# Cross-attention on eight cores: scores made twice, with mask and maximum in the contraction, in units of four per step

## What was changed

The scores are made twice, in units of one j: two heads (112 columns), four units a step, 64 in all. K of a step is evicted whole to k_hi and k_lo. Twelve DMAs copy it, 32 rows at a time, to kk, so that rows 0 to 95 of unit j hold the high, low and high part of its two heads; row 96 holds the mask bias, rows 97 and 98 hold -1. The queries are laid out to match in qt, with 1 in row 96.

First score_rows makes the scores with the queries on the partitions, 112 x 1500 in three banks. VectorE takes their maximum by rows, and makes a high and a low part of it. TensorE turns the three columns (ones, high, low) into rows 96 to 98, and ScalarE copies them to qt. Then score_keys makes the scores again, with the keys on the partitions and 99 rows in the contraction, so that mask and maximum are already in the sum, and ScalarE takes the exponential from PSUM into a ring of six units. The units of step t-1 run while step t is projected, and the product with V one step later.

GpSimd sums the chunks of each unit as a tree. The low parts of the context go to VectorE, but for three pieces of the first batch. The order of V and K projections, of the first loads and of the end changes with this.

```diff
-        s_buf = sb("s_buf", [P, 2, NCH, HW])
-        k_a = sb("k_a", [P, S], F32R)
-        k_b = sb("k_b", [P, S], F32R)
+        kk = sb("kk", [P, NJ, S], F32R)          # NJ = 4
+        k_hi = sb("k_hi", [P, S], F32R)
+        k_lo = sb("k_lo", [P, S], F32R)
+        p_ring = sb("p_ring", [P, NPR, NCH, PW])  # NPR = 6, NCH = 12, PW = 112
...
+            def load_keys(t, j):                  # sync
+                sp.wait_ge(k_lo_ready, (t + 1) * NQ)
+                if t:
+                    sp.wait_ge(keys_done, ((t - 1) * NJ + j + 1) * NSH)
+                if t % NG == 0 and t:
+                    mask_row(t // NG, j)
+                rows = slice(32 * j, 32 * j + 32)
+                sp.dma_start(kk[0:32, j].bitcast(F32), k_hi[rows].bitcast(F32)).then_inc(kk_loaded[j], 16)
+                sp.dma_start(kk[32:64, j].bitcast(F32), k_lo[rows].bitcast(F32)).then_inc(kk_loaded[j], 16)
+                sp.dma_start(kk[64:96, j].bitcast(F32), k_hi[rows].bitcast(F32)).then_inc(kk_loaded[j], 16)
...
-            def scores(t):                        # tensor
-                for c in range(NCH):
...
-                    for s, kk in enumerate((k_a, k_b)):
-                        w = kk[:, c * SC:(c + 1) * SC]
-                        o = bank[0:SC, s * HALF:(s + 1) * HALF]
-                        nc.tensor.matmul(o, w, qd_hi[:, g % 2, s], start=True, stop=False)
-                        mm = nc.tensor.matmul(o, w, qd_lo[:, g % 2, s], start=False, stop=True)
...
+            def score_rows(u):
+                t, j = divmod(u, NJ)
+                pe.wait_ge(kk_loaded[j], 48 * (t + 1))
...
+                if u:
+                    pe.wait_ge(max_row_ready, u)
+                q = qt[0:KR + 1, t % 2, j].rearrange("p h l -> p (h l)")
+                for c in range(NQ):
+                    mm = nc.tensor.matmul(ps_rows[0:PW, c, 0:SQ], q, kk[0:KR + 1, j, c * SQ:(c + 1) * SQ],
+                                          start=True, stop=True)
+                mm.then_inc(rows_done, 1)
+            def turn_max(u):
+                pe.wait_ge(max_ready, u + 1)
+                nc.tensor.matmul(ps_rows[KR:KR + 3, 0, 0:PW], m3[0:PW, u % 2], ident[0:PW, 0:PW],
+                                 start=True, stop=True, skip_group_check=True).then_inc(max_turned, 1)
+            def score_keys(u, i):
+                t, j = divmod(u, NJ)
+                n = u * NSH + i
+                if i == 0:
+                    pe.wait_ge(max_row_ready, u + 1)
+                if n >= 2:
+                    pe.wait_ge(exp_done, n - 1)
+                q = qt[0:KR + 3, t % 2, j].rearrange("p h l -> p (h l)")
+                for c in range(SH):
+                    at = (i * SH + c) * SC
+                    mm = nc.tensor.matmul(ps_keys[n % 2][0:SC, c * PW:(c + 1) * PW], kk[0:KR + 3, j, at:at + SC], q,
+                                          start=True, stop=True)
+                mm.then_inc(keys_done, 1)
...
+            for t in range(2, LAST):              # tensor
+                u = (t - 1) * NJ
+                score_rows(u)
+                project_k(t, 0)
+                turn_max(u)
+                project_k(t, 1, range(0, 1))
+                score_keys(u, 0)
+                score_keys(u, 1)
+                project_k(t, 1, range(1, 2))
+                score_keys(u, 2)
+                project_k(t, 1, range(2, 3))
+                score_rows(u + 1)
+                project_k(t, 1, range(3, 4))
+                times_v(t - 2)
+                denominators(t - 2)
+                turn_max(u + 1)
...
+                score_rows(u + 3)
+                project_v(t, 12, 19)
+                turn_max(u + 3)
+                project_v(t, 19, 21)
+                score_keys(u + 3, 0)
+                score_keys(u + 3, 1)
+                project_v(t, 21, 23)
+                score_keys(u + 3, 2)
+                project_v(t, 23, 24)
...
+            def evict_k_hi(t, q):                 # scalar
+                act.wait_ge(kproj_done, t * NQ + q + 1)
+                if t and q == 0:
+                    for j in range(NJ):
+                        act.wait_ge(kk_loaded[j], 48 * t)
+                nc.scalar.activation(k_hi[:, q * SQ:(q + 1) * SQ], part_bank(t, "k", q)[:, 0:SQ], ACT.Identity,
+                                     bias=bk_sb[:, g:g + 1]).then_inc(k_hi_ready, 1)
+            def evict_max(u):
+                act.wait_ge(max_turned, u + 1)
+                nc.scalar.copy(qt[KR:KR + 3, t % 2, j], ps_rows[KR:KR + 3, 0, 0:PW].rearrange(
+                    "p (h l) -> p h l", h=2)).then_inc(max_row_ready, 1)
+            def exps(u):
...
+                for i in range(NSH):
+                    n = u * NSH + i
+                    act.wait_ge(keys_done, n + 1)
+                    nc.scalar.activation(p_ring[0:SC, u % NPR, i * SH:(i + 1) * SH],
+                                         ps_keys[n % 2][0:SC, 0:SH * PW].rearrange("p (c n) -> p c n", c=SH),
+                                         ACT.Exp).then_inc(exp_done, 1)
+            for t in range(2, LAST):
...
+                evict_max(u)
+                evict_k_hi(t, 0)
+                exps(u)
+                if ahead:
+                    split_hi(b + 1, 0)
+                evict_k_hi(t, 1)
+                if ahead:
+                    split_hi(b + 1, 1)
+                evict_max(u + 1)
+                exps(u + 1)
...
+            def row_max(u):                       # vector
+                m = m_raw[0:PW, u % 2:u % 2 + 1]
+                hi = m3[0:PW, u % 2, 1:2]
+                dve.wait_ge(rows_done, u + 1)
+                nc.vector.tensor_reduce(m, ps_rows[0:PW, :, 0:SQ], AX.XY, ALU.max).then_inc(raw_max_ready, 1)
+                dve.wait_ge(raw_max_ready, u + 1)
+                nc.vector.tensor_scalar(hi.bitcast(F32R), m, FLOOR, None, ALU.max).then_inc(max_hi_ready, 1)
+                dve.wait_ge(max_hi_ready, u + 1)
+                nc.vector.scalar_tensor_tensor(out=m3[0:PW, u % 2, 2:3], in0=m, scalar=FLOOR, in1=hi,
+                                               op0=ALU.max, op1=ALU.subtract).then_inc(max_ready, 1)
+            for t in range(2, T):
...
+                row_max(u)
+                if g == 0:
+                    split_lo(b, 5)
+                evict_k_lo(t, 0)
+                row_max(u + 1)
+                evict_k_lo(t, 1)
+                if ahead:
+                    split_lo(b + 1, 0)
+                    split_lo(b + 1, 1)
+                if t < LAST:
+                    normalise(t - 2)
+                row_max(u + 2)
+                evict_k_lo(t, 2)
...
+            def chunk_sum(u):                     # gpsimd
+                part = p_ring[0:SC, u % NPR]
+                acc = p_tree[0:SC]
+                pool.wait_ge(exp_done, (u + 1) * NSH)
...
+                nc.gpsimd.tensor_tensor(acc, part[:, 0:6], part[:, 6:12], ALU.add).then_inc(tree_step, 1)
...
+                nc.gpsimd.tensor_tensor(acc[:, 0:3], acc[:, 0:3], acc[:, 3:6], ALU.add).then_inc(tree_step, 1)
...
+                nc.gpsimd.tensor_tensor(acc[:, 0], acc[:, 0], acc[:, 1], ALU.add).then_inc(tree_step, 1)
...
+                nc.gpsimd.tensor_tensor(p_sum[0:SC, t % 2, j], acc[:, 0], acc[:, 2], ALU.add).then_inc(sum_ready, 1)
```

More of the change, by code:

```diff
@@ L37 @@
 SQ = S // NQ
-CQ = NCH // NQ
+NV = 3
 NR = 3
-NV = 3
 DH = D // 2
-HW = HG * L
-HALF = HW // 2
+NJ = 4
 PW = 2 * L
+HW = NJ * PW
 NX = B * L
@@ L47 @@
 TR = NX // NT
+SH = 4
+NSH = NCH // SH
+NPR = 6
+KR = 96
 EPS = 1e-5
@@ L269, in load_piece, with load_queries @@
                     sp.wait_ge(c_hi_ready, before * NP + j + 1)
[L270 to L273, removed]
+                    sp.wait_ge(*low_split(before, j))
                 sp.dma_start(raw[:, i % NR], ctxT[b, i]).then_inc(raw_loaded[i % NR], 16)
[L276 to L279, removed]
+            def load_queries(b):
+                if b:
+                    sp.wait_ge(qt_ready, b * NG)
+                for j in range(NJ):
+                    for s, half in enumerate((0, 0, 1)):
+                        sp.dma_start(q32[32 * s:32 * s + 32, :, j],
+                                     q_nat[32 * j:32 * j + 32, half, :, b].bitcast(F32)).then_inc(q32_loaded, 16)
@@ new lines, in _ @@
+            sp.wait_ge(consts_set, 1)
+            sp.dma_start(kk[100:100 + B, 0].bitcast(F32), mask_bias).then_inc(mask_loaded, 16)
+            for j in range(NJ):
+                sp.dma_start(kk[KR:KR + 1, j].bitcast(F32), mask_bias[0:1]).then_inc(mask_row_loaded[j], 16)
+            sp.wait_ge(q_lo_ready, NG)
+            load_queries(0)
+            sp.wait_ge(mask_loaded, 32)
+            for j in range(NJ):
+                load_keys(0, j)
+            for i in range(NR):
+                load_piece(1, i)
@@ new lines, in project_q, with project_k @@
+                    mm.then_inc(qproj_done, 1)
+            def project_k(t, q, steps=range(KT)):
+                b, g = divmod(t, NG)
+                if steps[0] == 0:
```

(178 more changed lines are left out.)

787 lines of the change are left out of this document (328 added, 459 removed).

## The program it belongs to

```python
# x: 32 x 56 x 512, context: 32 x 1500 x 512, 32 heads of 16, all f32
Q = (x @ Wq.T + bq).reshape(B, L, NH, HD)
K = (context @ Wk.T + bk).reshape(B, Vn, NH, HD)
Vv = (context @ Wv.T + bv).reshape(B, Vn, NH, HD)
scores = jnp.einsum('blhd,bvhd->bhlv', Q, K) / np.sqrt(HD)
scores = jnp.where((mask != 0)[:, None, None, :], scores, -jnp.inf)
attn = jax.nn.softmax(scores, axis=-1)
ctx = jnp.einsum('bhlv,bvhd->blhd', attn, Vv).reshape(B, L, H)
x = x + ctx @ Wo.T + bo
out = (x - mean(x)) / sqrt(var(x) + 1e-5) * ln_g + ln_b
```

## The kernel as it stood

| kernel before | |
|---|---|
| median of three runs | 553.66 us |
| profiled execution, slowest core | 553.5 us (cores 541.1 to 553.5) |
| TensorE matmuls, busy | 474.0 us, 86% |
| VectorE | 456.1 us, 82% |
| ScalarE | 289.4 us, 52% |
| GpSimd | 306.9 us, 55% |
| granted TensorE clock, by core | 0.918 to 0.936 of full |
| chain that ended last | VectorE 46%, TensorE 35%, ScalarE 7% |

### Profiler output for the unedited kernel

How to read it: one execution, slowest core, us unless ns; L and a number is a source line. 1 busy time by engine, 2 the same in 40 slices (tenths; PEclk the granted TensorE clock), 3 DMA queues, 4 the chain that set the end, 5 groups by cost and what they waited for, 6 DMA issues and landing times.

```text
span 553.5 us, 10329 instructions; the slowest of 8 cores (541.1 to 553.5 us)
## 1 busy us (share of the span) xinstructions
PE 474.0 (86%) x4392; PEld 419.4 (76%) x4392; DVE 456.1 (82%) x463; ACT 289.4 (52%) x385; POOL 306.9 (55%) x186
## 2 busy tenths in 40 slices
PE   5789979789787998979798898988968898989693
PEld 5579959669676987968688796967957796977661
DVE  0758887996898787887898888889788889788876
ACT  1765636639255472747536282745816374463442
POOL 0353185852969181873696374584496738180451
PEclk9799979979799998988988998988979999998987
DMA  8640000031200000013200000003020000000201
GB/s 234 220 149 2 1 0 1 2 112 38 74 1 1 2 2 1 1 45 106 75 0 3 0 2 1 1 2 112 1 95 1 1 1 1 1 1 1 69 7 34
DMA packets 6863, 19.39 MB, mean 35 GB/s; under 512 B 866, under 2 KB 1506, under 8 KB 6690
## 3 DMA queue, kind: packets, MB, share of 16 engines
q1 hardware_dynamic: 6818, 18.75, 10.9%
HBM read 18.28 MB, written 0.46 MB: 34 GB/s over the span
## 4 chain that ended last, share of the span: by engine, by line
DVE 46%; PE 35%; ACT 7%; issue 6%; DMA 2%; SPq 1%; POOL 1%; DVEq 0%; POOLq 0%
DVE mx_sb L692 20%; DVE s_buf_sb L734 8%; ACT s_buf_sb L528 5%; PE ps_score L385 4%; PE ps_k L340 4%; PE ps_k L341 4%; PE ps_k L342 4%; PE ps_score L386 4%; PE ps_v L361 3%; DVE k_b_sb L672 3%; PE ps_v L362 3%; PE ps_v L363 3%; PE ps_max L395 2%; DVE mx_one_sb L708 2%; PE ps_o L427 2%
## 5 line engine op out<-in xcount | busy, mean ns | idle before, releaser
L881 POOL TENSOR_TENSOR p_two_sb<-s_buf_sb,p_two_sb 125x896 f32<-125x896 f32 x60 | 145.8, 2430 | 44.3 <-ACT s_buf_sb L528 37.5
L692 DVE TENSOR_TENSOR mx_sb<-s_buf_sb,mx_sb 125x896 f32<-125x896 f32 x64 | 118.3, 1848 | 4.9
L340 PE MATMUL ps_k<-c_hi_sb,wk_hi_sb 128*128 128x500 f32 x184 | 83.5, 454 | 34.5 <-DVE k_b_sb L672 30.2
L528 ACT ACTIVATE s_buf_sb<-s_buf_sb 125x1792 f32<-125x1792 f32 x48 | 81.7, 1702 | 56.3 <-DVE s_buf_sb L734 56.2
L361 PE MATMUL ps_v<-wv_hi_sb,c_hi_sb 128*125 128x256 f32 x368 | 106.1, 288 | 0.0
L362 PE MATMUL ps_v<-wv_lo_sb,c_hi_sb 128*125 128x256 f32 x368 | 105.7, 287 | 0.0
L363 PE MATMUL ps_v<-wv_hi_sb,c_lo_sb 128*125 128x256 f32 x368 | 105.2, 286 | 0.0
L734 DVE TENSOR_TENSOR s_buf_sb<-s_buf_sb,ps_max 125x1792 f32<-125x1792 f32 x45 | 89.5, 2016 | 9.0 <-PE ps_max L405 8.8
L520 ACT ACTIVATE k_a_sb<-ps_k,const_sb 64x500 fp32r<-64x500 f32 x46 | 30.8, 670 | 120.6 <-PE ps_k L342 120.3
L881 POOL TENSOR_TENSOR p_two_sb<-s_buf_sb 125x896 f32<-125x896 f32 x15 | 34.2, 2282 | 102.4 <-ACT s_buf_sb L528 102.2
L547 ACT ACTIVATE s_buf_sb<-ps_score,mask_bias_sb 125x448 f32<-125x448 f32 x144 | 81.8, 633 | 9.3 <-PE ps_score L386 7.9
(11 more groups left out here) (108 smaller groups left out, 886.6 us busy)
## 6 DMA issues: line engine op xcount, KB each, us to landing
raw_sb<-ctxT SPq DMA_DIRECT2D x24, 500.0 KB, 4.1
s_buf_sb<-wqT SPq DMA_DIRECT2D x4, 256.0 KB, 4.9
s_buf_sb<-wkT SPq DMA_DIRECT2D x4, 256.0 KB, 8.6
s_buf_sb<-wvT SPq DMA_DIRECT2D x2, 512.0 KB, 8.5
wo_out_sb<-woT SPq DMA_DIRECT2D x1, 1024.0 KB, 4.8
s_buf_sb<-xT SPq DMA_DIRECT2D x4, 112.0 KB, 6.4
y_sb<-x_rows SPq DMA_DIRECT2D x1, 448.0 KB, 4.1
out<-y_sb SPq DMA_DIRECT2D x2, 224.0 KB, 2.4
```

The costliest lines, as they stand in the source:

```text
L340: nc.tensor.matmul(bank, wk_hi[:, k, cols], c_hi[:, k, keys], start=(k == 0), stop=False)
L528: nc.scalar.activation(part, part, ACT.Exp).then_inc(exp_done, 1)
L692: nc.vector.tensor_tensor(acc, part[:, 2 * i + 2:2 * i + 4], acc if i else part[:, 0:2], ALU.max).then_inc(max_step, 1)
L881: nc.gpsimd.tensor_tensor(acc, part[:, 2 * i + 2:2 * i + 4], acc if i else part[:, 0:2], ALU.add).then_inc(sum_step, 1)
```

## Expected

Steps were taken as bound by a ring between TensorE and VectorE. 33.6 - 4 - 1.5 + 1 + 1.8 = 30.9 us a step, 36 us less overall, gave 553.7 - 36 = 518 us, range 492 to 548.

## Timing with the edit

About level: a run takes 0.48% more time than it did.

The changed kernel takes 554.97 us (median, 554.45 to 557.23), against 553.21 us for the kernel before in the same runs. The ratio is 1.0048, with a 95% interval of 1.0031 to 1.0066: slower by half a per cent. The forecast was 518 us. Ratios compare executions in the faster of the chip's two states; of the four executions of the kernel with the low parts of the context back on GpSimd, further down, one fell in the slower state (592.99 us) and is left out.

What follows compares the result with a forecast made beforehand.

Steps and rivals of the forecast that it cites:

- a ring between TensorE and VectorE: Mid-run step: the key projection stands 3.54 us for VectorE's chunk maxima, since k_b comes only after them.
- TensorE's work hardly changes, about 1 us more a step: TensorE, each step: loses 5.3 and about 1.7 us, gains 2.7, 4.4 and 0.8 us; about 1 us more.
- The transposes and the spreading of the maximum: TensorE, each step: work the change removes, taken as about 1.7 us.
- A step takes 33.6 us before and 30.9 after, 2.7 less: Mid-run (batch, group) step: 33.6 us before, 30.9 us after; over 13 to 14 steps 36 us less.
- The other two terms: Each step: roughly 4 us of TensorE's idle time saved and about 1.5 us from a better clock.
- Opening and end I take as even: Start and end of the kernel: no change in time, so only the steps' 36 us come off 553.7 us.
- these copies should mostly be hidden: The keys' copies through DMA: mostly hidden, with no time of their own in the step's sum.
- 0.4 to 0.5 us of new waiting a unit, 1.8 us a step: Each unit's rows, maximum, turn, ScalarE copy, keys: projections don't quite cover the copy, adding 1.8 us a step.
- The strongest way to the other side: About 1.5 us a unit stays open, clock falls: step 35 us, kernel about 572 us; slower by over 1%: 0.10.

## Afterwards

### Why the prediction was wrong

The forecast was 518 us, 36 us faster; measured were 554.97 us, 0.5% slower than the kernel before. I had given an outcome within 1% a chance of 0.06. The main cause is that what the steps gained was given back, most of it in the opening. Between the starts of the first key projections of steps 2 and 15, thirteen steps, the changed kernel is 27.1 us faster (395.5 instead of 422.6 us). Step 1 alone takes 49.4 us instead of 22.9 (it begins 4.8 us earlier, since the scores of step 0, 5.3 us, have moved behind its start), and the end 68.0 instead of 62.8. So the slowest cores of the two profiled executions are level, 553.2 and 553.5 us. Over the whole span TensorE's idle time fell from 79.5 to 46.4 us, and its busy time rose by as much, from 474.0 to 506.8. Point by point:

1. **"The key projection waits for a ring between TensorE and VectorE; without it TensorE sets the pace."** Right. TensorE's idle time over the thirteen steps fell from 52.2 to 7.2 us and the clock rose from 0.92 to 0.98. With two thirds of the first scores (queries on the partitions) left out an ordinary step fell from 29.2 to 27.4 us, by just the 1.8 us of those eight products. With two thirds of the maximum left out it didn't change.

2. **"TensorE's work hardly changes, about 1 us more a step."** This failed: it grew by 2.9 us, from 26.3 to 29.2 us at full clock. The transposes and the spreading of the maximum, which I took off at 1.7 us, take 0.8 us at full clock from start to start; my row of 1.08 us had the transposes at the lower clock, from start to end. A key product of 112 columns is spaced 0.103 us, hardly less than one of 224 columns (0.11), so 48 of them cost 4.9 us and not 4.4. The four turns are 0.29 us each, 1.2 us and not 0.8. Together these terms make 2.7 of the 2.9 us. The Trainium skill, page "TensorE: Matmul & The Clock Gate", section "LDWEIGHTS (loading the stationary operand)", gives a weight load about its columns divided by 1.2, in ns. By that rule 125 columns are an estimated 104 ns, and the products' spacing of 103 ns in the trace agrees with it, though the record of one such load lasts 0.19 us.

3. **"A step takes 33.6 us before and 30.9 after, 2.7 less."** The thirteen steps took 32.5 us on the mean before (27.9 to 37.1 each, on the slowest core; 31.8 to 32.5 by the core) and 30.4 after, 2.1 less on the slowest core. I had read the step before once, as the distance between two sets of transposes at a place where a new batch begins, 1.1 us too long. That 30.9 came so near is luck, as the errors in it cancel: a start 1.1 us too long, work 1.9 us too little, and new waits of 1.8 us where they came to 0.55. The other two terms held. The old idle time was 4.0 us a step, as I had it, and the lower clock cost 2.2 us a step before and 0.7 after, so the 1.5 us came back. The gain of thirteen steps is thus 27 us instead of 36.

4. **"Opening and end I take as even."** This is the step that cost most, and it cancelled the whole gain: +21.7 us to the start of step 2 and +5.2 us at the end. In the changed kernel keys and queries go through 24 copies of their own before the first maximum, issued from one queue at 0.6 to 0.95 us each; the last lands at 59.2 us. TensorE waits 7.2 us for the first unit's keys. There is one k_hi buffer (the high part of K, which the copies read), so ScalarE waits 17.2 us to evict the next K into it, and TensorE waits 4.4 us more. In all it stands for 13.6 us of the 49.4, and the mean clock of the step is 0.76. Ahead of step 1, too, TensorE's idle time rose, from 11.2 to 14.4 us, of which 12.6 are one wait for GpSimd's low parts of the context; no run was made on that wait. I had written that these copies should mostly be hidden. In the middle they are: ScalarE waits for them at most 1.1 us in a step. At the start there is nothing to hide them behind.

   With 6 of the 24 copies made, step 1 fell to 40.2 us and the kernel to 547.3 us. With the copies on two queues, and the next batch's loads held behind them, it took 550.9 us. So those 18 copies account for about 9 us of step 1. The rest is 14.6 us over an estimated 25.6 us of work (36 products of the key projection at 0.228 us, 72 of the value projection at 0.118, and the scores 8.9, which are 12 row products at 0.228, 48 key products at 0.103 and four turns at 0.29). In the run with 6 copies 6.3 us of it are idle time, and the other 8.4 us the same work at the lower clock. With two thirds of the maximum left out, 1 us less for each, step 1 of the changed kernel became 3.7 us shorter, so the chain of rows, maximum, turn and keys is part of it. Whether the clock would have stayed up with that chain alone shortened, no run shows.

   The end holds a whole set of scores, 8.9 us, that the kernel before has made by then, and TensorE's idle time in it fell from 16.1 to 11.2 us, so its 5.2 us are work moved and not a new wait.

5. **"0.4 to 0.5 us of new waiting a unit, 1.8 us a step."** Too much: TensorE's idle time is 0.55 us a step on the mean, and it lies elsewhere. Ten of the thirteen steps have 0.1 us or none. The three in which a batch begins took 33.1, 34.7 and 34.7 us. There VectorE makes a low part of the context (1.83 us, after waiting for ScalarE's high part) ahead of the row maximum that TensorE needs; in each of the three TensorE stands 2.27 us, and in the middle one the 7 us behind the wait ran at a clock of 0.53. With the low parts put back on GpSimd these steps took 30.6, 29.7 and 30.2 us, and the kernel 542.6 us, 0.979 of the kernel before (0.974 to 0.984). So this one part of the change cost 12 us, and without it the change would have been a gain of 2%.

6. **The strongest way to the other side** was a step of 35 us, 572 us in all, if the chain of the units stayed open everywhere. It didn't happen: ordinary steps are bound by TensorE. The single k_hi, which I had named there, did hold the kernel up, but in the opening, a stage that had no term in the sum.

### What to carry to other kernels

When a change trades waits in the steady state for a longer pipeline, give the opening and the end terms of their own: count the transfers that must leave one queue before the first unit can run, and what holds their buffer. Read the step time before as a mean between two far marks, not as one distance, and least of all one beside a boundary. Price the work taken off and put on at the same clock. Look at more cores than the slowest: here it hid that most cores became slower. Where an engine's slack is spent on side work, look at what stands in its queue right behind that work: VectorE was busy 45% of the time, and one split of 1.8 us in the wrong place, with the lower clock behind it, cost a step up to 5 us.

### What the runs showed of the hardware

- A wait of TensorE can cost more than its length. In the same step, run with and without two thirds of the maximum, a wait of 0.58 us left the granted clock at 1.00 and the step at 29.8 us; one of 2.27 us was followed by 7 us at 0.53, near the level of 1.2 GHz (half of full), and the step took 34.7 us. A step of the kernel before with waits of 0.93, 0.51 and 0.21 us also kept 1.00. The cost isn't fixed by the wait: behind another wait of 2.27 us the mean clock of the step was 0.95 instead of 0.90, and it took 33.1 us.
- A second issuing queue didn't help by itself: 557.56 us instead of 554.97. While ScalarE and SyncE both issued copies, an issue took up to 1.1 us instead of at most 0.95, and the last key copy took 10.1 us to land when three 500 KB loads had been issued ahead of it from the other queue, 5.3 us with these loads held back. The Trainium skill, page "DMA: Bandwidth & Descriptors", section "Issuing engines are not separate DMA queues", says that DMAs started from several engines run on the same 16 DMA engines and interleave, and that only sequencer time is saved; both runs agree.
- Halving the moving columns of an F32R product from 224 to 112 (with 99 rows in the contraction instead of 128, and the same 125 stationary columns) took its spacing only from 0.11 to 0.103 us.
